# The first half of the tokens alone in the prologue, and the first step of the loop written out

### What is the reference?

```python
mod = (_silu(c) @ wmod).reshape(1, 6, 1, 256)
sa, ca, ga, sb, cb, gb = (mod[:, i] for i in range(6))
ga = (2 * (ga >= 0) - 1) * jnp.maximum(jnp.abs(ga), 0.25)   # gb alike
h = _layernorm(x) * (1 + ca) + sa
x = x + ga * attn(h)
h = _layernorm(x) * (1 + cb) + sb
x = x + gb * ffn(h)

# attn: 16 heads of 128, window of 64 keys
n = h * rsqrt(mean(h * h) + 1e-6) * norm_w
Q, K, V = (n @ W.T + n @ A.T @ B.T / 16 for W, A, B in qkv)   # LoRA of rank 16
Q, K = rope(Q), rope(K)
out = softmax(Q @ K.T / sqrt(128) + mask) @ V
attn = h + (out @ Wo.T + out @ oA.T @ oB.T / 16)

# ffn: 8 experts of 176, top 2 by softmax, and a shared expert of 352
y = sum of the two chosen experts, (silu(x @ w1) * (x @ w3)) @ w2, by their gates
ffn = y + (silu(x @ sw1) * (x @ sw3)) @ sw2
```

### Which lines change?

- Order of the prologue: VectorE and ScalarE take the first four blocks of tokens up to `hi_t`/`lo_t` before they touch the other four; TensorE starts the first two projections before the modulation columns and gate rows, with fewer filler matmuls ahead of the transposes and some after them; the LoRA fills come behind `Q4`, `Q5` in the ring. The column and gate products change PSUM banks (1 and 3).
- GpSimd no longer waits for all of `h_normed`.
- The first two steps are written out ahead of the loop. The first one has lists of its own, which hold what stood at the prologue's end: the gates (`K`), the gating and split of the first output weights (`GW`, `WH`, `WL`), and the start of the residual in two halves (`R`).
- The end of a step: `V3`, `X2`, `X3`, then `G2`, `Q7`, then `W2`, `W3`.
- The routing gates are stored by expert, (8, 1024), so a row is read in one piece.

```diff
-           ("Q", 6), ("O", 2), ("O", 3), ("G", 2), ("Q", 7), ("X", 2), ("X", 3), ("V", 3),
+           ("Q", 6), ("O", 2), ("O", 3), ("V", 3), ("X", 2), ("X", 3), ("G", 2), ("Q", 7),
            ("W", 2), ("W", 3)]
...
-            ("QA", 5), ("W", 0), ("N", 2), ("W", 1), ("N", 3), ("QA", 6), ("G", 2), ("QA", 7),
-            ("XL", 2), ("XL", 3), ("W", 2), ("W", 3)]
+            ("QA", 5), ("W", 0), ("N", 2), ("W", 1), ("N", 3), ("QA", 6), ("XL", 2), ("XL", 3),
+            ("G", 2), ("QA", 7), ("W", 2), ("W", 3)]
...
+ACT_FIRST.insert(ACT_FIRST.index(("O", 1)) + 1, ("WH", 0))
+DVE_FIRST.insert(DVE_FIRST.index(("QA", 1)) + 1, ("K", 0))
+POOL_FIRST = [("A", 0), ("QB", 1), ("GL", 0), ("GW", 0), ("QB", 3), ("WL", 0), ("R", 0), ("PG", 0),
+              ("PL", 0), ("GL", 1), ("QB", 5), ("R", 1), ("GL", 2), ("QB", 7), ("GT", 0)]
...
 AHEAD = [("G", 0), ("G", 1), ("G", 2), ("Q", 0), ("Q", 1), ("Q", 2), ("Q", 3), ("V", 0), ("V", 1),
-         ("P", 0), ("G1", 0), ("G1", 1), ("G1", 2), ("Q", 4), ("Q", 5), ("V", 2), ("Q", 6), ("Q", 7),
+         ("Q", 4), ("Q", 5), ("P", 0), ("G1", 0), ("G1", 1), ("G1", 2), ("V", 2), ("Q", 6), ("Q", 7),
          ("V", 3)]
...
-            with eng.Fori(0, PAIRS // 2 - 1) as i:
+            step(0, 0, 0, first, FILL_AT)
+            step(1, 1, 0, order, FILL_AT)
+            with eng.Fori(1, PAIRS // 2 - 1) as i:
...
-            pool.wait_ge(h_normed, NB)
             for m in range(1, 3):
                 lo_of_weights(pool, m + 1, 0, m)
...
+            rotate(ahead("Q", 5), 5, 0)
             for m in range(3):
                 lo_of_weights(pool, m + 4, 1, m)
-            pool.wait_ge(rotated, 8)
...
-            pool.wait_ge(mod_kept, 4)
-            gate_wo(pool, ahead("P", 0), 1, 0)
-            rotate(ahead("Q", 5), 5, 0)
-            lo_of_wo(1, 0)
             rotate(ahead("Q", 7), 7, 0)
             pool.wait_ge(rotated, 12)
-            lo_of_lora(3)
-            for half in range(2):
+            lo_of_lora(pool, 3)
+            def begin_residual(half):
                 view = res[:, 4 * half:4 * half + 4]
-                pool.wait_ge(mod_kept, 4)
...
# VectorE's prologue
-            invert(slice(0, 4), 1)
             scale_h(0)
-            shift_h(0)
-            invert(slice(4, NB), 2)
-            scale_h(1)
+            invert(slice(0, 4), 1)
+            shift_h(range(0, 4))
+            fold(ahead("G", 0), 16, 0, 0)
             mean_square(0)
-            fold(ahead("G", 0), 16, 0, 0)
             normalise_h(0)
-            shift_h(1)
-            fold(ahead("G", 1), 16, 0, 1)
             lo_of_weights(dve, 1, 0, 0)
             lo_of_h(0)
             lo_of_h(1)
-            mean_square(1)
+            fold(ahead("G", 1), 16, 0, 1)
             fold(ahead("G", 2), 16, 0, 2)
-            normalise_h(1)
+            moments(1)
+            scale_h(1)
+            invert(slice(4, NB), 2)
+            shift_h(range(4, NB))
             dve.wait_ge(ld_tab, 32)
             turn(ahead("Q", 0), 0, 0)
+            mean_square(1)
+            turn(ahead("Q", 1), 0, 1)
+            normalise_h(1)
             lo_of_h(2)
-            turn(ahead("Q", 1), 0, 1)
             lo_of_h(3)
             turn(ahead("Q", 2), 1, 2)
             turn(ahead("Q", 3), 1, 3)
+            turn(ahead("Q", 4), 2, 4)
+            turn(ahead("Q", 5), 2, 5)
             fold_wo(ahead("P", 0), 16, 0)
...
-            keep_gates()
-            turn(ahead("Q", 4), 2, 4)
-            turn(ahead("Q", 5), 2, 5)
...
# VectorE in a step
-                        dve.wait_ge(res_done, 4)
+                        if not isinstance(p, int) or p > 0 or n >= 2:
+                            dve.wait_ge(res_done, 4)
+                        else:
+                            dve.wait_ge(res_done, 2)
...
# TensorE's prologue
-            keep_clock(14)
+            keep_clock(10)
             pe.wait_ge(ld_id, 16)
...
             turn_h(0)
             turn_h(1)
+            keep_clock(10)
+            pe.wait_ge(w_lo_done, 1)
+            pe.wait_ge(h_lo, 2)
+            project(ahead("Q", 0), 0, 0)
+            project(ahead("Q", 1), 0, 1)
             pe.wait_ge(ld_mod_b, 16)
...
-            modulation(bank[1][:, 0:D], 2 * D, D)
-            modulation(bank[1][:, D:2 * D], 5 * D, D).then_inc(mod_ready, 1)
-            pe.wait_ge(w_lo_done, 1)
-            pe.wait_ge(h_lo, 2)
-            project(ahead("Q", 0), 0, 0)
-            project(ahead("Q", 1), 0, 1)
-            turn_h(2)
-            turn_h(3)
+            modulation(bank[3][:, 0:D], 2 * D, D)
+            modulation(bank[3][:, D:2 * D], 5 * D, D).then_inc(mod_ready, 1)
             pe.wait_ge(w_lo_done, 2)
             project(ahead("Q", 2), 0, 2)
             project(ahead("Q", 3), 0, 3)
             pe.wait_ge(w_lo_done, 3)
             values(ahead("V", 0), 0, 0)
+            turn_h(2)
+            turn_h(3)
             values(ahead("V", 1), 0, 1)
+            pe.wait_ge(h_lo, 4)
+            project(ahead("Q", 4), 0, 4)
+            project(ahead("Q", 5), 0, 5)
             pe.wait_ge(all_lo, 1)
             lora_wo(ahead("P", 0), 2)
             for m in range(3):
                 lora(ahead("G1", m), 2, m)
-            pe.wait_ge(h_lo, 4)
-            project(ahead("Q", 4), 0, 4)
-            project(ahead("Q", 5), 0, 5)
             values(ahead("V", 2), 0, 2)
...
# the gates, on their way through memory
-            sp.dma_start(gates, gate_t).then_inc(gates_out, 16)
+            for b in range(NB):
+                sp.dma_start(gates[:, b * 128:b * 128 + 128], gate_t[b * E:b * E + E]) \
+                    .then_inc(gates_out, 16)
```

More of the change, by code:

```diff
@@ L37 @@
             ("V", 1), ("E", 2), ("X", 0), ("X", 1), ("E", 3), ("PH", 0), ("GH", 1), ("T", 2),
-            ("V", 2), ("T", 3), ("O", 2), ("O", 3), ("GH", 2), ("X", 2), ("X", 3), ("V", 3),
+            ("V", 2), ("T", 3), ("O", 2), ("O", 3), ("V", 3), ("X", 2), ("X", 3), ("GH", 2),
             ("GR", 0)]
@@ L42 @@
             ("QA", 3), ("M", 2), ("M", 3), ("P", 0), ("QA", 4), ("XL", 0), ("XL", 1), ("G", 1),
[2 rows of a table removed]
[2 rows of a table added]
 POOL_STEP = [("A", 0), ("QB", 1), ("GL", 0), ("QB", 3), ("PG", 0), ("PL", 0), ("GL", 1), ("QB", 5),
              ("GL", 2), ("QB", 7), ("GT", 0)]
+ACT_FIRST = [e for e in ACT_STEP]
+ACT_FIRST.insert(ACT_FIRST.index(("O", 1)) + 1, ("WH", 0))
+DVE_FIRST = [e for e in DVE_STEP]
+DVE_FIRST.insert(DVE_FIRST.index(("QA", 1)) + 1, ("K", 0))
+POOL_FIRST = [("A", 0), ("QB", 1), ("GL", 0), ("GW", 0), ("QB", 3), ("WL", 0), ("R", 0), ("PG", 0),
+              ("PL", 0), ("GL", 1), ("QB", 5), ("R", 1), ("GL", 2), ("QB", 7), ("GT", 0)]
 PE_TAIL = [(0, "S", 0), (0, "Q", 0), (0, "Q", 1), (0, "V", 0), (0, "T", 0), (0, "Q", 2),
@@ L252, in build, with steps @@
         block = ctx.enter_context(nc.Block())
-        def steps(eng, order, tail, step):
-            with eng.Fori(0, PAIRS // 2 - 1) as i:
+        def steps(eng, first, order, tail, step):
+            step(0, 0, 0, first, FILL_AT)
+            step(1, 1, 0, order, FILL_AT)
+            with eng.Fori(1, PAIRS // 2 - 1) as i:
                 for slot in range(2):
@@ L285, in lo_of_weights, with lo_of_lora @@
             eng.wait_ge(w_lo_done, count)
+        def lo_of_lora(eng, count):
+            eng.wait_ge(lora_hi, count)
+            eng.tensor_tensor(out=lora_p[32:64], in0=lora_raw[32:64],
+                               in1=lora_p[32:64].bitcast(f32), op=ALU.subtract).then_inc(lora_lo, 1)
+            eng.wait_ge(lora_lo, count)
         def gate_wo(eng, of, count, slot):
@@ L391, in step @@
                         .then_inc(v_late[part], 16)
-            steps(sp, PE_STEP, SP_TAIL, step)
+            steps(sp, PE_STEP, PE_STEP, SP_TAIL, step)
             def load_up(c):
@@ L416, in spread_gates @@
                     sp.dma_start(
[L417 to L420, removed]
+                        gate_rows[a:b, c % 2].rearrange("p h n -> p (h n)"),
+                        gates[of:of + 1].broadcast_to([b - a, T])).then_inc(ld_gate[c % 2], 16)
             sp.wait_ge(w_lo_done, 3 * PAIRS)
@@ L429, in _ @@
             sp.wait_ge(gates_kept, 1)
-            sp.dma_start(gates, gate_t).then_inc(gates_out, 16)
-            sp.wait_ge(gates_out, 16)
+            for b in range(NB):
+                sp.dma_start(gates[:, b * 128:b * 128 + 128], gate_t[b * E:b * E + E]) \
+                    .then_inc(gates_out, 16)
+            sp.wait_ge(gates_out, 16 * NB)
             for c in range(SHARED, CH):
@@ L478, in _ @@
             pool.wait_ge(all_lo, 1)
-            lo_of_lora(2)
+            lo_of_lora(pool, 2)
             rotate(ahead("Q", 1), 1, 0)
             rotate(ahead("Q", 3), 3, 0)
+            rotate(ahead("Q", 5), 5, 0)
             for m in range(3):
                 lo_of_weights(pool, m + 4, 1, m)
-            pool.wait_ge(rotated, 8)
             pool.wait_ge(mod_ready, 3)
@@ L511, in step @@
                         rotate(fill(p, at["Q", n]), n, 1 - slot)
```

(71 more changed lines are left out.)

### Where does the old version spend its time?

One profiled execution on the slowest core, in us unless ns is written; L12 is line 12 of the kernel. 1 busy time (PEld: TensorE's weight loads), 2 busy tenths in 40 slices (PEclk: granted clock), 3 DMA queues, 4 the chain that ended last, 5 costly groups with the idle time before them and its releaser, 6 DMA issues.

```text
span 451.3 us, 10256 instructions
## 1 busy us (share of the span) xinstructions
PE 432.7 (96%) x3895; PEld 382.7 (85%) x3895; DVE 292.5 (65%) x521; ACT 229.4 (51%) x643; POOL 206.3 (46%) x165
## 2 busy tenths in 40 slices
PE   8998988999999999999999999997999999999996
PEld 7787777889889889889898988987888788888885
DVE  3989656667567577477567564767866266666654
ACT  3452764455566456657446546556484243443421
POOL 0069998555555635635645542621242234324400
PEclk9699999999999999999999999999899999999999
DMA  8911430610430250060070031006020354635122
GB/s 239 356 56 36 105 113 2 147 73 1 96 119 0 60 155 0 20 195 0 0 215 0 0 89 42 1 3 188 22 71 17 91 129 103 132 96 110 51 47 93
DMA packets 25003, 36.95 MB, mean 82 GB/s; under 512 B 2320, under 2 KB 18128, under 8 KB 24528
## 3 DMA queue, kind: packets, MB, share of 16 engines
q1 hardware_dynamic: 24832, 36.59, 29.6%
q10 hardware_dynamic: 144, 0.00, 0.0%
HBM read 27.63 MB, written 1.08 MB: 64 GB/s over the span
## 4 chain that ended last, share of the span: by engine, by line
PE 81%; DVE 7%; POOL 6%; DMA 3%; issue 2%; ACT 1%; SPq 0%; POOLq 0%; DVEq 0%; ACTq 0%
PE bank L1160 50%; PE bank L1419 7%; PE bank L1320 6%; PE bank L1348 6%; PE bank L1331 3%; PE bank L1216 2%; DMA x_sb<-gates 2%; DVE o_lo L1008 2%; PE bank L1178 1%; PE bank L1360 1%; POOL res L499 1%; PE bank L1233 1%; POOL w_lo L282 1%; DVE rot_b L869 1%; PE bank L1169 1%
## 5 line engine op out<-in xcount | busy, mean ns | idle before, releaser
L1160 PE MATMUL bank<-hi_t,w_hi 128*128 128x512 f32 x240 | 96.6, 402 | 2.6 <-DVE rot_b L871 1.0
L1160 PE MATMUL bank<-lo_t,w_hi 128*128 128x512 f32 x240 | 94.3, 393 | 0.0
L1160 PE MATMUL bank<-hi_t,w_lo 128*128 128x512 f32 x240 | 93.7, 390 | 0.0
L710 ACT ACTIVATE probs<-probs,neg_max 128x128 f32<-128x128 f32 x128 | 49.7, 396 | 33.9 <-DVE neg_max L999 33.9
L1160 PEld LDWEIGHTS bank<-hi_t,w_hi 128*128 128x128 f32 x240 | 45.2, 189 | 11.7 <-issue 2.6
L1160 PEld LDWEIGHTS bank<-hi_t,w_lo 128*128 128x128 f32 x240 | 45.1, 188 | 10.0
L282 POOL TENSOR_TENSOR w_lo<-w_raw,w_hi 128x512 fp32r<-128x512 f32 x23 | 30.2, 1312 | 50.8 <-DVE q_t L904 25.2
L1160 PEld LDWEIGHTS bank<-lo_t,w_hi 128*128 128x128 f32 x240 | 45.4, 189 | 6.5
L529 POOL TENSOR_TENSOR w_lo<-w_raw,w_hi 128x512 fp32r<-128x512 f32 x14 | 18.5, 1323 | 62.9 <-ACT w_hi L690 62.9
L1160 PE MATMUL bank<-wo_hi,o_hi 128*128 128x256 f32 x128 | 37.8, 296 | 6.1 <-DVE o_lo L1008 6.1
L996 DVE TENSOR_TENSOR probs<-bank,mask_sb 128x512 f32<-128x512 f32 x32 | 21.9, 686 | 31.6 <-PE bank L1320 31.6
(11 more groups left out here) (145 smaller groups left out, 1159.2 us busy)
## 6 DMA issues: line engine op xcount, KB each, us to landing
w_raw<-in_w_qkv SPq DMA_DIRECT2D x8, 768.0 KB, 5.9
v_off<-v_sb SPq DMA_DIRECT2D x7, 512.0 KB, 6.0
w_raw<-in_w_up SPq DMA_DIRECT2D x14, 256.0 KB, 6.0
lora_raw<-in_lora_pairs SPq DMA_DIRECT2D x9, 384.0 KB, 4.8
v_off<-v_sb SPq DMA_DIRECT2D x7, 448.0 KB, 4.0
x_sb<-gates SPq DMA_DIRECT2D x10, 256.0 KB, 7.0
wo_raw<-in_w_o SPq DMA_DIRECT2D x8, 256.0 KB, 5.7
wo_raw<-in_w_down SPq DMA_DIRECT2D x14, 128.0 KB, 5.7
```

The costliest lines, as they stand in the source:

```text
L710: last = act.activation(probs[:, n % 2, b * 128:b * 128 + 128], probs[:, n % 2, b * 128:b * 128 + 128], ACT.Exp, bias=neg_max[:, n % 2, b: ...
L1160: last = pe.matmul(dst, lhs(a, at), rhs(b, at), start=n == 1, stop=n == 3 * len(contraction), **more)
```

### How fast was the old version?

| | |
|---|---|
| time, median of 3 runs | 454.33 us (453.59 to 457.31) |
| profiled execution | 453.05 us, its span 451.3 us |
| TensorE matmul busy | 432.7 us (96%) |
| VectorE / ScalarE / GpSimd busy | 292.5 / 229.4 / 206.3 us |
| mean granted TensorE clock | 0.987; 0.66 from 10 to 20 us |
| idle of TensorE for the low part of o (`o_lo`), all steps | 6.1 us |

### Did it help?

New time over old: 1.0084, so slower.

The changed kernel takes 458.91 us (median of 11 runs, 456.11 to 461.40); the kernel before takes 454.33 us over 11 runs (451.73 to 459.46). The ratio is 1.0084, with a 95% interval of 1.0055 to 1.0113. The profiled execution took 456.99 us, its span 455.1 us.

What follows compares the result with a forecast made beforehand. The prediction took TensorE to bound the kernel, busy for 432.7 of 451.3 us. Its terms summed as 454.3 + 1.6 - 3.0 - 1.4 = 451.5 us, range 447 to 456.

Steps and rivals of the forecast that it cites:

- The prologue: Before the first scores: projection starts 1.7 us earlier, 3.3 us of modulation follow the projections; first scores about 1.6 us later.
- The rival that the forecast named: VectorE becomes the limit before the first rotations, bubbles cost 3 us, residual passes still delay output: about 459 us; slower by over 1% 0.11.
- The first step: First step's o_lo: GpSimd starts earlier and residual passes are spread, taking off TensorE's 3.0 us wait: -3.0.
- The step's end: Six looped steps: a LoRA and a projection between last transposes and output product cut 3.2 us of o_lo waits: -1.4.
- The gates by expert: Routing gates' transfers: storage by expert only shortens transfers that no wait of TensorE names: 0.

### Why was the prediction wrong?

The forecast was 451.5 us (447 to 456); measured were 458.91. The main cause of the measured outcome is a collision of two engines that the change brings about. GpSimd used to wait until VectorE had normalised all of h. Without that wait its LoRA splits and rotations run while VectorE shifts and normalises the second half, and VectorE's instructions stand still behind them: 5.38 us instead of 1.14 for the normalise, 3.59 instead of 1.67 for the shift. TensorE then waits 5.00 us ahead of the transposes of the second half of h, and runs at half clock behind this hole. With that one wait put back (behind GpSimd's weight splits) the kernel took 452.62 us instead of 458.91, and 0.9969 of the time before (0.9935 to 1.0003) instead of 1.0084 (1.0055 to 1.0113). With the normalise moved to ScalarE instead, the hole shrank to 1.33 us and the kernel took 455.57 us. It takes both edits, though: the early GpSimd, and VectorE's work on the second half moved later. In the kernel before, letting GpSimd go early made no difference that can be told (453.35 us, 0.9984 of the time before, 0.9937 to 1.0030); its normalise took 2.17 us there, and TensorE waited 0.7 for it.

The Trainium skill's page "SBUF — State Buffer", section "Who interferes with whom", says that VectorE and GpSimd share a pair of SBUF ports, which an instruction of either holds for its whole length while the other blocks, and that VectorE contends for it with two SBUF inputs, against a GpSimd instruction that reads SBUF, or in a two-port mode, which `tensor_scalar` can enter. This case's traces agree: beside GpSimd a `tensor_scalar` took 2.51 us (0.35 elsewhere), a `scalar_tensor_tensor` with two SBUF inputs 2.40 (0.48 elsewhere), and the rotation with one input in PSUM kept its 0.69. The standstill is measured; that the ports are the reason is argued from these three, and no run isolates it.

Point by point:

- **The prologue, forecast +1.6 us at the first scores, was +7.4 between the two profiled executions.** This is the step that failed. The forecast took TensorE to be dense from the first projection to the first scores, and added only the modulation that moved behind the projections (3.3 us), less a start 1.7 us earlier. The modulation did cost the 3.3 us. The first projection started 5.2 us earlier, but the early clock has a part in that: from 10 to 20 us it was 1.00 in this execution and 0.66 in the one of the kernel before. With GpSimd held back, where it was 0.66 too, the start was 2.0 us earlier, so this term was about right. What failed is the density: TensorE's waits in the stretch rose from about 1.5 us (1.04 + 0.23 + 0.20) to 8.8 (1.38 + 5.00 + 0.84 + 0.76 + 0.81). By these, 3.3 - 5.2 + 7.3 = 5.4 us. Of the other 2.0, about 1.5 are the half clock behind the hole: from the first of the eight transposes to the first matmul behind them it took 1.62 us, and from there to the twelfth matmul 2.08, against 0.85 and 1.39 at full clock with the normalise on ScalarE.
- **What filled those waits.** Holding GpSimd back shortened the stretch from 33.8 to 28.9 us, so 4.9 are the collision, net of what the hold costs. It still had 4.2 us of waits for VectorE. Of these, 1.40 are such a cost, as VectorE stood still for 2.40 us there until GpSimd's late rotations were done. At most 2.8 are VectorE's longer queue, in which the second half's statistics, scaling and shift now lie ahead of the rotations that free the banks; no run took that queue apart. The rival that the forecast named, at 459 us, was this queue with residual passes that still delay the output product. That it came within 0.1 us of the measured time is luck: the queue had the smaller share, the residual passes delayed nothing on TensorE, and 454.3 + 1.6 + 3 = 458.9 left the 1.4 of the step's end out.
- **The first step, forecast -3.0, was -2.7 us**, if all that the stretch gained beside the step's end is put down to it; no run took it alone. The wait of 3.0 us for the low part of o is down to 0.2. With only the old step order put back, the stretch from the first to the last scores took 254.2 us, against 256.9 before. The forecast gave GpSimd's earlier start a part in this gain; with GpSimd held back the same stretch took 252.6 us, just as in the changed kernel, so the early start was not needed for it.
- **The step's end, forecast -1.4, was -1.6 us**: 254.2 to 252.6 us for the same stretch.
- **The gates by expert, forecast 0**: from the last scores to the end it is 149.8 us against 149.1. The layout was not run alone.

The diff had the cause in plain sight: the removed line was a wait for VectorE by an engine that needed nothing of what it waited for, as none of those GpSimd instructions reads the normalised h or writes over it. The forecast read "GpSimd starts earlier" as gain only.

### What carries over to other kernels?

A wait that no data explains may keep two engines apart; before it is taken out, look at what will then run side by side, and on which instructions' outputs the critical engine waits. An engine's busy time can hold standstill: compare the mean duration of the same form in two places, not the busy share. And when idle time is filled by moving work, the work that filled it before (here 3.3 us of modulation) has to be paid somewhere else.

### What did the runs show of the hardware?

- GpSimd's instructions came through one after the other while VectorE's waited: against `lora_p`, and then two rotations, VectorE got in about one instruction per instruction of GpSimd (GpSimd's ended at 33.15, 34.48 and 35.75 us, VectorE's at 33.30, 34.64 and 35.90). Even an instruction on four elements a partition took 1.12 us instead of 0.17. The `bn_stats` statistics beside GpSimd's weight split kept their time (1.40 us for four, with and without).
- The early clock differs between executions. From 10 to 20 us the granted clock was 0.66 in the profile of the kernel before, 1.00 in the changed kernel's, 0.66 with GpSimd held back, 0.83 with GpSimd let go early and with the normalise on ScalarE, and 0.63 with the old step end. The LoRA matmuls there took 4.48 to 4.91 us where the clock was 0.66 or 0.63, and 2.82 us where it was 0.83 or 1.00, and the first projection of the changed prologue started between 18.94 and 23.10 us. So the changed kernel's profile is one of its better executions (456.99 us against a median of 458.91), and marks are best compared as stretches.
